# Last norm of a decoder layer: deviation and scaling moved to ScalarE, its steps spread over expert blocks

## What was changed

What was VectorE's normalise goes to ScalarE: Identity of acc with a scale (rstd3) and a bias (nmr3, minus mean times rstd3), four instructions for each quad. What was GpSimd's rstd goes to ScalarE as well: the logarithm of variance plus eps (lnv3), then the exponential of -1/2 times that. VectorE gets one small instruction for each quad, shift, which makes nmr3. GpSimd keeps the scatter and the sends.

join is cut into four steps (add, twice, stats, moments). With them and deviation (ScalarE), shift (VectorE) and normalise (ScalarE) a quad has seven steps, which stand beside seven blocks in a row, at the end of the loop's turn. The first four quads start at blocks 60, 64, 68 and 72; the last step of quad 3 is beside block 78, the turn behind the last block. Quads 4 to 7 come after the loop, in the order: steps add to deviation of quad 4; add to deviation of quad 5, shift and normalise of 4; add to deviation of 6, shift and normalise of 5; and so on. SP's order is unchanged.

```diff
         acc = [sb(f"acc{p}", [128, FB, D]) for p in range(2)]
         st3 = sb("st3", [128, FB, 6])
         mv3 = [sb(f"mv3{p}", [128, FB, 2]) for p in range(2)]
-        ve3 = sb("ve3", [128, FB])
+        nmr3 = [sb(f"nmr3{p}", [128, FB]) for p in range(2)]
+        lnv3 = [sb(f"lnv3{p}", [128, FB]) for p in range(2)]
         rstd3 = [sb(f"rstd3{p}", [128, FB]) for p in range(2)]
         yo = [sb(f"yo{p}", [128, FB, D]) for p in range(2)]
 
@@ -1411,7 +1412,8 @@
         acc_step = sem("acc_step")
         st3_ready = sem("st3_ready")
         mv3_ready = sem("mv3_ready")
-        ve3_ready = sem("ve3_ready")
+        lnv3_ready = sem("lnv3_ready")
+        nmr3_ready = sem("nmr3_ready")
         rstd3_ready = sem("rstd3_ready")
         yo_ready = sem("yo_ready")
         stored = [sem(f"stored{p}") for p in range(2)]
@@ -1429,10 +1431,22 @@
             ROUTED.setdefault(k - SINK * SINKHORN_ITERS // 2 + (1 if k > COUNT else 0), []).append((1, k))
         DISPATCHED = 24
 
-
-        JOINED = {0: 65, 1: 70, 2: 75}
-        DEVIATED = {0: 55, 1: 59, 2: 66}
-        FINISHED = {0: 69, 1: 74, 2: 78}
+        JOINED = {0: 60, 1: 64, 2: 68, 3: 72}
+        STEPS = {"add": 0, "twice": 1, "stats": 2, "moments": 3, "deviation": 4, "shift": 5, "normalise": 6}
+
+
+        late_steps = [(name, q) for q, first in JOINED.items() for name, later in STEPS.items() if first + later > NB]
+        left = list(range(len(JOINED), len(plan.quads)))
+        for q in left:
+            late_steps += [(name, q) for name in ("add", "twice", "stats", "moments", "deviation")]
+            if q > left[0]:
+                late_steps += [("shift", q - 1), ("normalise", q - 1)]
+        late_steps += [("shift", left[-1]), ("normalise", left[-1])]
+
+        def steps_beside(i):
+
+            return [(name, q) for q, first in JOINED.items() for name, later in STEPS.items()
+                    if first + later == i <= NB]
 
         block = phase.enter_context(nc.Block())
 
@@ -1476,22 +1490,10 @@
                     answered[g], bass.IndirectOffsetOnAxis(goes_to[g][:, j:j + 1], 0), ysb[:, i, :], None,
                     bounds_check=plan.size[g] * 2 * S + plan.blocks[g] * 128 - 1, oob_is_err=False).then_inc(y_sent[g], 16)
 
-            def rstd(q):
-                wait(pool, rstd3_ready, q)
-                pool.wait_ge(mv3_ready, FB * (q + 1))
-                nc.gpsimd.tensor_tensor(ve3[:], mv3[q % 2][:, :, 1], eps[:], ALU.add).then_inc(ve3_ready, 1)
-                pool.wait_ge(ve3_ready, q + 1)
-                nc.gpsimd.tensor_tensor(rstd3[q % 2][:], ve3[:], mhalf[:], ALU.pow).then_inc(rstd3_ready, 1)
-
             for i in range(NB):
                 if i == DISPATCHED:
                     routing.pool_dispatch(pool, 1, placed[1], 0, plan.size[1], cleared, scattered[1])
-                for q, sent in DEVIATED.items():
-                    if sent == i:
-                        rstd(q)
                 send(i)
-            for q in range(len(DEVIATED), len(plan.quads)):
-                rstd(q)
 
         @block.scalar
         def _(act):
@@ -1509,6 +1511,21 @@
                 act.wait_ge(ht_filled, i + 1)
                 wait(act, y_filled, i - 1)
                 nc.scalar.activation(hT[i % 2][:].rearrange("p c s -> p (c s)"), ps[:, HT, 0:FF], ACT.Copy).then_inc(ht_done, 1)
+
+            def deviation(q):
+                act.wait_ge(mv3_ready, FB * (q + 1))
+                nc.scalar.activation(lnv3[q % 2][:], mv3[q % 2][:, :, 1], ACT.Ln, bias=eps[:, 0:1]).then_inc(lnv3_ready, 1)
+                act.wait_ge(lnv3_ready, q + 1)
+                nc.scalar.activation(rstd3[q % 2][:], lnv3[q % 2][:], ACT.Exp, scale=-0.5).then_inc(rstd3_ready, 1)
+
+            def normalise(q):
+                act.wait_ge(nmr3_ready, q + 1)
+                wait(act, stored[q % 2], 16 * quads_before(q % 2, q))
+                for j in range(FB):
+                    nc.scalar.activation(yo[q % 2][:, j, :], acc[q % 2][:, j, :], ACT.Identity, bias=nmr3[q % 2][:, j:j + 1],
+                                         scale=rstd3[q % 2][:, j:j + 1]).then_inc(yo_ready, 1)
+
+            quad_steps = {"deviation": deviation, "normalise": normalise}
 
             split_x(0)
             for i in range(NB + 1):
@@ -1520,6 +1537,12 @@
                     relu(i)
                 if i >= 1:
                     hidden_back(i - 1)
+                for name, q in steps_beside(i):
+                    if name in quad_steps:
+                        quad_steps[name](q)
+            for name, q in late_steps:
+                if name in quad_steps:
+                    quad_steps[name](q)
 
         @block.vector
         def _(dve):
@@ -1556,26 +1579,33 @@
                 dve.wait_ge(y_filled, i + 1)
                 nc.vector.tensor_scalar(ysb[:, i, :], ps[:, DOWN, 0:D], weight[g][:, j:j + 1], None, ALU.mult).then_inc(y_done, 1)
 
-            def join(q):
-                a, y, b0 = acc[q % 2], yq[q % 2], plan.quads[q][1]
+            def add(q):
                 dve.wait_ge(yq_loaded[q % 2], 16 * (quads_before(q % 2, q) + 1))
                 wait(dve, yo_ready, FB * (q - 1))
-                nc.vector.tensor_tensor(a[:], y[:, :, 0:D], y[:, :, D:2 * D], ALU.add).then_inc(acc_step, 1)
+                nc.vector.tensor_tensor(acc[q % 2][:], yq[q % 2][:, :, 0:D], yq[q % 2][:, :, D:2 * D], ALU.add).then_inc(acc_step, 1)
+
+            def twice(q):
+                b0 = plan.quads[q][1]
                 dve.wait_ge(acc_step, 2 * q + 1)
-                nc.vector.scalar_tensor_tensor(a[:], x2_all[:, b0:b0 + FB, 0:D], 2.0, a[:], ALU.mult, ALU.add).then_inc(acc_step, 1)
+                nc.vector.scalar_tensor_tensor(acc[q % 2][:], x2_all[:, b0:b0 + FB, 0:D], 2.0, acc[q % 2][:], ALU.mult, ALU.add)\
+                    .then_inc(acc_step, 1)
+
+            def stats(q):
                 dve.wait_ge(acc_step, 2 * q + 2)
                 for j in range(FB):
-                    nc.vector.bn_stats(st3[:, j, :], a[:, j, :]).then_inc(st3_ready, 1)
+                    nc.vector.bn_stats(st3[:, j, :], acc[q % 2][:, j, :]).then_inc(st3_ready, 1)
+
+            def moments(q):
                 dve.wait_ge(st3_ready, FB * (q + 1))
                 for j in range(FB):
                     nc.vector.bn_aggr(mv3[q % 2][:, j, :], st3[:, j, :]).then_inc(mv3_ready, 1)
 
-            def normalise(q):
+            def shift(q):
                 dve.wait_ge(rstd3_ready, q + 1)
-                wait(dve, stored[q % 2], 16 * quads_before(q % 2, q))
-                for j in range(FB):
-                    nc.vector.tensor_scalar(yo[q % 2][:, j, :], acc[q % 2][:, j, :], mv3[q % 2][:, j, 0:1], rstd3[q % 2][:, j:j + 1],
-                                            ALU.subtract, ALU.mult).then_inc(yo_ready, 1)
+                nc.vector.scalar_tensor_tensor(nmr3[q % 2][:], mv3[q % 2][:, :, 0], -1.0, rstd3[q % 2][:], ALU.mult, ALU.mult)\
+                    .then_inc(nmr3_ready, 1)
+
+            quad_steps = {"add": add, "twice": twice, "stats": stats, "moments": moments, "shift": shift}
 
             split_x(0)
             for i in range(NB + 2):
@@ -1589,17 +1619,12 @@
                     answer(i - 2)
                 for g, k in ROUTED.get(i, ()):
                     routing.dve(dve, g, k)
-                for q, beside in JOINED.items():
-                    if beside == i:
-                        join(q)
-                for q, beside in FINISHED.items():
-                    if beside == i:
-                        normalise(q)
-            for q in range(len(JOINED), len(plan.quads)):
-                join(q)
-                if q > len(JOINED):
-                    normalise(q - 1)
-            normalise(len(plan.quads) - 1)
+                for name, q in steps_beside(i):
+                    if name in quad_steps:
+                        quad_steps[name](q)
+            for name, q in late_steps:
+                if name in quad_steps:
+                    quad_steps[name](q)
 
         @block.tensor
         def _(pe):
```

## The program it belongs to

```python
x = _layernorm(x + self_attention(x))      # 16 heads of 64, causal, rotary
x = _layernorm(x + cross_attention(x, ctx))  # 16 heads of 8 over 4 key heads
x = _layernorm(x + _L0_ffn_ref(x, ...))

def _L0_ffn_ref(x, ...):   # 8 experts, 256 wide, 2 per token
    gates = _sinkhorn((x @ router_w.T + router_b) / temp)      # 3 iterations
    topk_vals, topk_idx = top_k(gates, 2)
    all_out = (relu(x @ wg[e]) * (x @ wp[e])) @ wo[e]
    return x + sum over the two of all_out[topk_idx] * topk_gates

def _layernorm(x, axis=-1, eps=1e-05):
    m = jnp.mean(x, axis=axis, keepdims=True)
    v = jnp.var(x, axis=axis, keepdims=True)
    return (x - m) / jnp.sqrt(v + eps)
```

## Baseline

| | |
|---|---|
| time, median of 3 runs | 991.87 us (991.46, 991.87, 995.86) |
| the profiled execution | 997.48 us, span 995.7 us |
| mean granted clock of TensorE | 0.947 |
| busy: PE, DVE, ACT, POOL | 88%, 74%, 69%, 57% |
| experts' phase | about the last 200 us of the span |

### Profiler output for the unedited kernel

How to read it: one execution, slowest core, us unless ns; L and a number is a source line. 1 busy time by engine, 2 the same in 40 slices (tenths; PEclk the granted TensorE clock), 3 DMA queues, 4 the chain that set the end, 5 groups by cost and what they waited for, 6 DMA issues and landing times. The chain is left out here.

```text
span 995.7 us, 23083 instructions
## 1 busy us (share of the span) xinstructions
PE 875.5 (88%) x6694; PEld 680.1 (68%) x6694; DVE 733.4 (74%) x2148; ACT 686.6 (69%) x2423; POOL 566.7 (57%) x862
## 2 busy tenths in 40 slices
PE   4999999999999999999999987899997499989830
PEld 3777777777777777777777766677775366767620
DVE  3578888888888888888887888888886267645655
ACT  3687888878888888888887885687884154535410
POOL 5665555555555555555555554788884034777371
PEclk8999999999999999999999999899997599989975
DMA  4990000000000000000000000010000321142223
GB/s 126 253 102 11 10 8 8 8 10 8 8 13 8 8 8 8 8 11 8 9 13 6 10 9 7 20 34 31 24 21 20 84 72 36 51 136 97 67 91 116
DMA packets 63299, 39.17 MB, mean 39 GB/s; under 512 B 15904, under 2 KB 60192, under 8 KB 63232
## 3 DMA queue, kind: packets, MB, share of 16 engines
q1 hardware_dynamic: 58688, 28.89, 13.1%
q0 software_dynamic: 4544, 9.45, 2.8%
HBM read 21.51 MB, written 16.81 MB: 38 GB/s over the span
## 5 line engine op out<-in xcount | busy, mean ns | idle before, releaser
L458 ACT ACTIVATE prob<-ps,negmax 128x128 f32<-128x128 f32 x512 | 181.3, 413 | 9.5 <-DVE negmax L577 9.5
L378 POOL TENSOR_TENSOR prob<-prob,recip 128x512 f32<-128x512 f32 x128 | 136.9, 1078 | 42.4 <-DVE recip L582 42.3
L466 ACT ACTIVATE xprob<-ps,xmax 128x128 f32<-128x128 f32 x512 | 144.8, 421 | 20.0 <-DVE xmax L577 20.0
L387 POOL TENSOR_TENSOR qk_sin<-qk,sin_sb 128x128 f32<-128x128 f32 x256 | 115.5, 471 | 59.4 <-ACT qk L445 59.0
L458 ACT ACTIVATION_READ_ACCUMULATOR prob<-ps,negmax 128x1 f32 x512 | 130.0, 254 | 0.0
L577 DVE TENSOR_REDUCE xmax<-ps 128x4 f32<-128x512 f32 x128 | 87.3, 689 | 33.2 <-PE ps L866 32.9
L1475 POOL DMA_INDIRECT answered<-ysb,goes_to x78 | 76.3, 978 | 57.6 <-DVE ysb L1557 40.8
L445 ACT ACTIVATE qk<-ps 128x512 f32<-128x512 f32 x128 | 74.1, 605 | 49.3 <-PE ps L783 49.2
L393 POOL TENSOR_TENSOR qk<-qk_cos,qk_sin 128x256 f32<-128x256 f32 x128 | 94.5, 739 | 20.2 <-DVE qk_cos L586 20.2
L402 POOL TENSOR_TENSOR ve<-mv,eps 128x1 f32<-128x1 f32 x64 | 12.1, 189 | 159.2 <-DVE mv L600 158.8
L781 PE MATMUL ps<-w_lo,xT_hi 128*128 128x512 f32 x192 | 91.4, 476 | 7.4 <-DVE xT_lo L611 7.4
(11 more groups left out here) (204 smaller groups left out, 2253.4 us busy)
## 6 DMA issues: line engine op xcount, KB each, us to landing
xg<-placed SPq DMA_DIRECT2D x8, 528.0 KB, 7.5
yq<-answered SPq DMA_DIRECT2D x8, 512.0 KB, 3.9
placed<-blank_x SPq DMA_DIRECT2D x1, 3008.0 KB, 26.5
xf<-in_x SPq DMA_DIRECT2D x32, 64.0 KB, 1.9
xres<-in_x SPq DMA_DIRECT2D x32, 64.0 KB
cx<-in_ctx SPq DMA_DIRECT2D x32, 64.0 KB, 1.8
out_y<-yo SPq DMA_DIRECT2D x8, 256.0 KB, 2.4
placed<-blank_x SPq DMA_DIRECT2D x1, 1984.0 KB, 23.2
```

Source lines behind the costliest of these rows:

```text
L378: nc.gpsimd.tensor_tensor(prob[:, n], prob[:, n], recip[:, n, :, None].broadcast_to([128, 4, S]), ALU.mult).then_inc(normed, 1)
L387: last = nc.gpsimd.tensor_tensor(sines[:, :, side, :], part[:, :, 1 - side, :], table, ALU.mult)
L458: last = nc.scalar.activation(prob[:, n, j, :], bank(name)[:, j * S:(j + 1) * S], ACT.Exp, bias=negmax[:, n, j:j + 1], accum_out=sums[:, n ...
L466: last = nc.scalar.activation(xprob[:, n, g, :], bank(name)[:, g * S:(g + 1) * S], ACT.Exp, bias=xmax[:, n, g:g + 1])
```

## A guess before measuring

GpSimd's order, waiting for VectorE's moments, was taken to set the end, not the experts. Last send 13.5 us earlier, tail 2.6 longer: -10.9 us, from a median of 991.87 to 981.0, range 975.5 to 987.

## Timing with the edit

Change in run time: -1.4%.

The changed kernel takes 980.4 us (median of 4 runs, 978.5 to 981.7), the kernel before 993.9 us in the same comparison (4 runs, 991.5 to 997.7). The ratio is 0.986, with a 95% interval of 0.9835 to 0.9884: 11.5 to 16.4 us faster. The forecast was 981.0, in a range of 975.5 to 987.

What follows compares the result with a forecast made beforehand.

Steps and rivals of the forecast that it cites:

- That GpSimd's order held the last send back: End of the blocks: GpSimd waited 15.9 us for VectorE's moments with sends queued; freed, the last send leaves 13.5 us earlier.
- The step from the last answer's end to its send: GpSimd, behind the blocks: the last send follows the last answer by 0.30 us, the idle time each send shows.
- When the last answer comes: Blocks up to the last: they lose 3.2 us to the quads' work instead of 6.2, so it comes 3.0 earlier.
- The 1.4 us for the spread steps on VectorE: Beside the blocks: 0.15 us per quad plus 0.4 for each of blocks 63 and 71, bounds 0 and 3.
- Quad 0's load: Block 60: it lands at 915.2, before VectorE's first addition needs it; no cost, under 2 us of cover.
- The price of Identity with two pointer operands: ScalarE's scaling: starts 0.32 us apart, 0.49 for one, 1.45 for a run of four.
- The tail: From quad 5's landing to the last scaling: 13.5 us becomes 16.1, 2.6 longer, with four scaling runs on the path.
- What follows (store, end) stays: Behind the last scaling: the stretch to the end of the span keeps its length.
- (a): Whole kernel: the forecast itself, a gain of 8 to 16 us; chance 0.84.
- (b): Rival: ScalarE holds the experts back, scalings costing full length; gain 1.5 us, or about 7 with half; chance 0.08.
- (c): Rival: Identity needs another ScalarE table, two loads or 2.57 us per quad; 9.2 us slower, 1001; chance 0.03.
- (d): Rival: sends land earlier but an unseen stretch, such as loads beside late sends, takes their place; 987 to 993; chance 0.05.

Runs made afterwards that it cites:

- base: The kernel before, unchanged, run and profiled once more; it ended at 993.0 us.
- e6_deviation_only: The kernel before with only the deviation moved from GpSimd to ScalarE, joins whole, VectorE still scaling; 978.6 us, ratio 0.9841 to the kernel before.
- e8_scaled_twice: The changed kernel with ScalarE scaling quads 0 to 3 twice beside the blocks, first into a spare buffer; ratio 0.9884 to the kernel before.
- e4_gpsimd_deviates: The changed kernel with the deviation put back on GpSimd, spread steps and ScalarE's scaling kept; ratio 0.9929 to the kernel before.

## Review

### Why the prediction came out

**That GpSimd's order held the last send back** was right. With the order alone mended the last send follows the last answer by 1.1 us; with the deviation back on GpSimd it is 5.5 us late again. The step from the last answer's end to its send was mis-sized: 0.78 us and not 0.30. The 0.30 is the idle time between two sends that are queued; a send for which GpSimd had been waiting starts 0.78 us behind the end of its answer, at each of the last five. One of them:

```profile
948.12 0.34 DVE L1580 TENSOR_SCALAR ysb<-ps,weight 128x128 f32<-128x128 f32 x1
949.24 0.97 POOL L1489 DMA_INDIRECT answered<-ysb,goes_to  x1 [0.87 <-DVE ysb L1580]
```

The last send landed in 2.67 instead of 2.24 us, since it took 1.40 us on GpSimd instead of 0.97.

**When the last answer comes**: forecast 3.0 us earlier, measured 4.6 against the first profile and 3.4 against base. From block 55's h to block 77's it is 46.7 us before, 45.5 in base, 42.1 and 41.8 in the two profiles of the changed kernel. At the prediction's pace of 14.75 us for eight blocks the 22 would take 40.6, so the loss is 6.1 or 5.0 us before, and 1.6 or 1.2 after, where 3.2 was forecast. The 1.4 us for the spread steps on VectorE were too much: blocks 60 to 63, with quad 0's four steps, take 7.3 and 7.1 us against 7.0 in base. The 0.45 us for a scaling on ScalarE were about right, although a run took 1.64 us instead of 1.45: blocks 66 and 67 take 4.03 us together, and 3.47 in e6_deviation_only, which has no quad's work there. But only three scalings, not four, stand ahead of the last answer, since quad 3's is beside block 78. The mean clock of 0.91 in the earlier trace rows, which the prediction took for what follows such a stall, is not in base, with the same stall of 1.83 us, nor in e8_scaled_twice, with three of 1.9; both have 1.00 there.

**Quad 0's load** was not covered in full. In the changed kernel's first profile VectorE waits 0.38 us for it before the first addition, which the prediction had named as a sign of being wrong; in the nine other runs with the steps spread in this way it waits for nothing there. The signs of being right came: no wait of GpSimd for moments, stalls of TensorE of 0.2 to 0.3 us beside the scalings, runs of 1.64 us, one table load, a tail of 16.3 us. The last send, at 951.92, is just ahead of the 952 to 957 that were named, in a profile that reaches block 55 1.8 us earlier.

**The price of Identity with two pointer operands** was mis-sized: 0.482 us for one and 1.64 for four, starts (1.64 - 0.48) / 3 = 0.39 apart, where I had 0.49, 1.45 and 0.32 from the exponential. The second pointer shows in full in the spacing, not by half. The Trainium skill, page "ScalarE: Activation LUTs", section "What ACT_TABLE_LOAD costs", comes to 280 + 107 + 93 = 480 ns for one, less 93 = 387 ns apart, and to some 1.6 us for a run of four, an estimate from its figures. The trace agrees, with 482 ns, 0.39 and 1.64 us.

**The tail**: 2.6 us longer forecast, 2.8 measured, by the mechanism described: additions of quads 6 and 7 behind ScalarE, 2.16 us each. That the size fits as well is in part luck. The scaling's run was 0.19 us dearer than forecast, and the step from the moments to the scaling 0.18 us cheaper (0.47 us, from 961.50 to 961.97, where 0.65 was forecast).

**"What follows (store, end) stays"** is the step that failed. It had a gain of 4.7 us in it. The row for it was there in the profile of before, a wait of the sync engine of 4.9 us for nothing but the closing of the phase, and the sum stopped at the last scaling. Here it is, before and then after:

```profile
SPq L1367 <- PEq L1367: 4.9, 1, 4.9
```

```profile
SPq L1367 <- PEq L1367: 0.2, 1, 0.2
```

The prediction took a power off GpSimd at 986.0 and asked only who waits for its result, not what stands behind it in GpSimd's own list: the drain.

**The sum**: -10.9 forecast. By milestones it is -14.2 (quad 5 lands earlier), +2.8 (tail) and -4.7 (rest), -16.1 against the first profile, and -14.7 against base; the timed ratio gives 11.5 to 16.4. The forecast gain is just short of that. By the terms that it did add up, send and tail, the gain against base is 10.0 us (quad 5 lands 12.7 earlier, the tail is 2.7 longer), close to the 10.9; the 4.7 us of the drain come on top. The forecast time of 981.0 was still within a microsecond. It was taken from a median of 991.87, and with one run more the kernel before stands at 993.87; and the medians show 13.5 us of the 14.7 that the profiles show. So the time was hit with a term of 4.7 us missing: that closeness is luck.

**Rivals.** (a) happened. (b) did not: e8_scaled_twice shows what it would have been, with twice the work. (c) did not: there is one table load in the trace (1.28 us), and Identity ran among relu, copy, logarithm and exponential without another. The Trainium skill says on the same page, section "Table sets: the hidden batching unit", that identity is in every set. The trace agrees. (d) did not. The rule of the Trainium skill that plain multiplications belong on VectorE (same page, section "Rules for kernel authors") is borne out in the tail, where VectorE's scaling saves 3 us, and for all scalings together (69.5 against 71.9 us). Beside the blocks alone it is not: there VectorE's scaling costs TensorE 2.4 us of stalls against 0.8.

### What to carry to other kernels

An engine that sends or issues in a fixed order should hold nothing that waits for another engine's late work: three numbers in GpSimd's list were worth 7 us. Cut a step that is longer than the slack of one block into pieces that fit (2.4 us here), and measure the slack by adding work, not by the busy share. Behind the last block the question is another one: there every hand-over between two engines is on the path, so order the steps so that one engine's round trip lies beside the other's work (5.6 us here, together with quad 7's scaling on VectorE), and follow each engine's list to the very end, its closing drain included.

### What was not expected of the hardware

GpSimd's closing drain ends 8.4 us behind its last work, whatever that was, where the changed kernel's drain on VectorE takes 0.2 us. It costs nothing if GpSimd is done early enough. In all runs in which GpSimd ends with its last send, the span ends 2.7 to 2.8 us behind the last scaling; with a wait or a small sum for quad 7 it is 5.2, with the power 6.8 to 7.5.

The last send took 1.40 us instead of 0.97 in every run but three (the kernel before, base and e4_gpsimd_deviates, where the last send begins when quad 4's sums are over). In each of the other eleven VectorE was in the middle of quad 4's doubling when it began:

```profile
951.78 0.69 DVE L1590 SCALAR_TENSOR_TENSOR acc<-x_all,acc 128x512 f32<-128x512 f32 x1
951.92 1.40 POOL L1489 DMA_INDIRECT answered<-ysb,goes_to  x1 [0.37 <-issue]
```

The traces show a rule here. From 895 on, in the fourteen traces, 57 sends begin while an addition or a doubling of 128x512 runs on VectorE. Each takes longer than 0.97 us by what was left of that instruction, less 0.12 us, within 0.02 us where 0.18 us or more were left (in two of 47 cases it is 0.07 us more). Here 0.55 us were left and the send took 0.43 us more; the longest, 1.51 us, is in e4_gpsimd_deviates. A send that was already running when the addition began took 0.97, as beside block 60, and so did 30 sends that began while the statistics ran. So the send waits for VectorE's instruction in some way; through what the two engines meet is not shown. In the changed kernel it costs 0.4 us, since the last send is on the path.
